# Six of eight inputs transposed by VectorE in 32 x 32 squares instead of by TensorE, and 87 steps of the filling reordered

**Profile.** How to read it: one execution, slowest core, us unless ns; L and a number is a source line. 1 busy time by engine, 2 the same in 40 slices (tenths; PEclk the granted TensorE clock), 3 DMA queues, 4 the chain that set the end, 5 groups by cost and what they waited for, 6 DMA issues and landing times.

```text
span 1029.2 us, 17632 instructions
## 1 busy us (share of the span) xinstructions
PE 1004.3 (98%) x6310; PEld 818.2 (79%) x6310; DVE 723.0 (70%) x1314; ACT 426.5 (41%) x929; POOL 566.2 (55%) x628
## 2 busy tenths in 40 slices
PE   8989799999999999999999999999999999999996
PEld 5578688888888888888888888888888888888885
DVE  6687666776677677777767767776777767686454
ACT  4765344334343433434344343433434433334342
POOL 4578655654746466374745646475564656565210
PEclk9999899999999999999999999999999999999998
DMA  8655112323222322423134232233223232222332
GB/s 253 204 194 175 62 39 64 104 83 83 82 73 83 97 68 83 113 92 63 52 92 111 75 82 87 63 98 84 73 81 83 64 85 58 82 78 88 92 110 76
DMA packets 78075, 95.98 MB, mean 93 GB/s; under 512 B 32672, under 2 KB 37408, under 8 KB 77988
## 3 DMA queue, kind: packets, MB, share of 16 engines
q1 hardware_dynamic: 77490, 94.77, 32.0%
q10 hardware_dynamic: 498, 0.08, 0.0%
HBM read 77.26 MB, written 11.27 MB: 86 GB/s over the span
## 4 chain that ended last, share of the span: by engine, by line
PE 87%; DVE 5%; issue 3%; ACT 2%; POOL 2%; DMA 0%; ACTq 0%; POOLq 0%; SPq 0%; DVEq 0%
PE gate_up L1048 14%; PE gate_up L1049 14%; PE bank L902 10%; PE bank L903 10%; PE bank L904 10%; PE down L1059 7%; PE down L1060 7%; PE bank L1008 5%; PE spectrum L902 1%; PE spectrum L903 1%; PE spectrum L904 1%; PE bank L974 1%; PE bank L983 1%; DVE tmp L809 1%; POOL acc L690 1%
## 5 line engine op out<-in xcount | busy, mean ns | idle before, releaser
L696 POOL TENSOR_TENSOR acc<-acc,tmp 128x256 f32<-128x256 f32 x160 | 123.5, 772 | 152.1 <-DVE tmp L809 140.9
L809 DVE TENSOR_TENSOR tmp<-spectrum,filt 128x512 f32<-128x512 f32 x256 | 173.1, 681 | 0.0
L661 ACT ACTIVATE hid<-gate_up,gate_scale 128x256 f32<-128x256 f32 x176 | 83.0, 471 | 216.9 <-PE gate_up L1049 215.6
L1048 PE MATMUL gate_up<-x2T_hi,wg_sb 128*128 128x256 f16 x704 | 165.0, 275 | 0.0
L1049 PE MATMUL gate_up<-x2T_lo,wg_sb 128*128 128x256 f16 x704 | 163.3, 273 | 0.0
L1049 PE MATMUL gate_up<-x2T_lo,wu_sb 128*128 128x256 f16 x704 | 163.3, 273 | 0.0
L1048 PE MATMUL gate_up<-x2T_hi,wu_sb 128*128 128x256 f16 x704 | 163.2, 273 | 0.0
L690 POOL TENSOR_TENSOR acc<-acc,tmp 128x512 f32<-128x512 f32 x96 | 126.5, 1318 | 54.7 <-DVE tmp L809 54.0
L902 PE MATMUL bank<-xT_hi,win_hi 128*128 128x512 f32 x360 | 149.0, 414 | 2.3 <-POOL win_lo L679 1.7
L1059 PE MATMUL down<-wd_sb,hid_hi 128*128 128x512 f32 x352 | 148.8, 423 | 0.4 <-DVE hid_lo L892 0.2
L903 PE MATMUL bank<-xT_lo,win_hi 128*128 128x512 f32 x360 | 142.8, 397 | 0.0
(11 more groups left out here) (159 smaller groups left out, 1907.5 us busy)
## 6 DMA issues: line engine op xcount, KB each, us to landing
wd_sb<-wd_scratch SPq DMA_DIRECT2D x176, 256.0 KB, 2.7
xstage<-in_x SPq DMA_DIRECT2D x32, 256.0 KB, 4.1
x<-in_x SPq DMA_DIRECT2D x28, 256.0 KB, 2.9
out<-x SPq DMA_DIRECT2D x28, 256.0 KB, 3.3
x<-in_win SPq DMA_DIRECT2D x12, 256.0 KB, 4.1
acc<-in_decay SPq DMA_DIRECT2D x4, 256.0 KB
x<-in_wout SPq DMA_DIRECT2D x4, 256.0 KB, 2.9
x2T_hi<-in_wu SPq DMA_DIRECT2D x4, 256.0 KB, 4.0
```

The costliest lines, as they stand in the source:

```text
L696: G.tensor_tensor(acc[:, i, 0, :], acc[:, i, 0, :], t[:, 1, :], ALU.subtract)
L809: TT(dst, spectrum[j % 2][:, :, :], k_part, ALU.mult).then_inc(made_done, 1)
L1048: mm(dst, w[:, kb, rows(q)], x2T_hi[:, kb, ts], start=kb == 0, stop=False)
```

**Timings so far.**

- timed, median of 3: 1030.18 us
- profiled execution, its own time: 1031.07 us
- its span in the trace: 1029.2 us
- busy: PE (TensorE): 1004.3 us, 98%
- busy: DVE (VectorE): 723.0 us, 70%
- busy: POOL (GpSimd): 566.2 us, 55%
- busy: ACT (ScalarE): 426.5 us, 41%
- PE busy in 0 to 75 us: 65.9 of 75 us
- PE busy in 75 to 100, 100 to 125, 125 to 150 us: 24.47, 19.66, 24.43 us
- granted clock there: 0.89, 0.86, 1.00
- PE busy in 150 to 1000 us: 849.8 of 850 us
- DVE busy in 600 to 800 us: 145.6 of 200 us
- DMA share of 16 queues, 150 to 1000 us: 0.20 to 0.42, mostly 0.3
- down weight block, 256 KB, issue to landing: 2.7 us (median of 176)
- block of x for the transposes, 256 KB: 4.1 us (median of 32)

**Reference program.**

```python
def attn(x):                                   # x: 512 x 512 of one sequence
    u = (x @ in_proj_w.T + in_proj_b).T        # 1536 channels
    uc = causal_conv_3_taps(u, short_w) + short_b
    x0, x1, v = split(uc, 3)
    k = filter_k(L, small sine MLP) * decay    # 512 channels x 512
    v = fftconv(v * x1, k) + (v * x1) * filter_bias
    return (v * x0).T @ out_proj_w.T + out_proj_b
def ffn(x):
    q = lambda y, wq, s: y @ ((wq - 128.0) * s[:, None]).T
    return q(silu(q(x, wq_gate, s_gate)) * q(x, wq_up, s_up), wq_down, s_down)
x = layernorm(x + attn(x))                     # x: 8 x 512 x 512
x = layernorm(x + ffn(x))                      # hidden 1408
```

**Modification.** Sequences 2 to 7 (BY_SQUARES) are no longer transposed by TensorE. Their blocks are loaded with a rearranged address pattern, 32 x 32 squares of x placed so that squares stand at their transposed positions, in pieces of 128 bytes; VectorE then turns each square, into the tile of the block before ("xturn", four of 128 x 512 a sequence, in beats 2 to 5 of the odd step before), and the split reads SBUF instead of PSUM in beats 7 to 10. The four loads of a sequence go to beats 1, 3, 5 and 7 of the even step before that (sequence 2 has all four in beat 10 of step 2), where all four stood in one beat. The residual of the last sequence is loaded on its own. Sequence 1 keeps its transposes, now in two beats, and GpSimd's product v1 waits for one more projection. Besides, a table FILLING, of the same kind as EMPTYING, puts 87 steps of the first part of the list behind other steps.

```diff
+BY_SQUARES = range(2, NSEQ)
+SQUARE = 32
...
-    if n == 1 and beat == 9:
-        steps += [("xt", 1, tb) for tb in range(TB)]
-    if beat in (9, 10) and n > 1 and n % 2 == 1 and n + 1 < HALVES:
+    if beat in (9, 10) and n % 2 == 1 and n + 1 < HALVES and (n + 1) // 2 not in BY_SQUARES:
         steps += [("xt", (n + 1) // 2, 2 * (beat - 9) + b) for b in range(2)]
...
+    following = (n + 1) // 2
+    if n % 2 == 1 and following in BY_SQUARES:
+        if beat in (2, 3, 4, 5):
+            steps += [("xturn", following, beat - 2)]
+        if beat in (7, 8, 9, 10):
+            steps += [("xsplit", following, beat - 7)]
...
-    if beat == 10 and n % 2 == 1 and n + 3 < HALVES:
-        steps += [("xload", (n + 3) // 2, tb) for tb in range(TB)]
+
+    if n % 2 == 0 and n // 2 + 1 in BY_SQUARES:
+        if n == 2 and beat == 10:
+            steps += [("xload", 2, kb) for kb in range(CB)]
+        elif n > 2 and beat in (1, 3, 5, 7):
+            steps += [("xload", n // 2 + 1, beat // 2)]
...
+FILLING = {
+    ("xsplit", 0, 1): [("xt", 0, 2), ("xsplit", 0, 2)],
...
+        ("acc", 0, 2, 2, 1), ("y", 0, 0)],
...
+    ("acc", 0, 1, 3, 1): [("mul", 0, 2, 3, 0), ("mul", 0, 2, 3, 1), ("code", 15)],
...
+    ("xsplit", 1, 1): [("z", 0, 2)],
+    ("acc", 1, 0, 1, 0): [("y", 0, 3)],
+    ("acc", 1, 0, 1, 1): [("conv", 2, 0, 0), ("mul", 1, 1, 1, 0), ("acc", 1, 1, 1, 0), ("mul", 1, 1, 1, 1),
+        ("acc", 1, 1, 1, 1)],
+    ("ip", 2, 1, 1): [("ip", 2, 0, 2), ("op", 0, 0)],
...
+    ("code", 32): [("stat", LN1, 0, 0)],
+    ("acc", 1, 2, 3, 1): [("vsplit", 2, 0), ("conv", 2, 1, 2), ("vsplit", 2, 1)],
+    ("x2t", 0, 0): [("mul", 1, 3, 3, 0), ("acc", 1, 3, 3, 0), ("mul", 1, 3, 3, 1), ("acc", 1, 3, 3, 1)],
...
+    ("acc", 2, 1, 1, 1): [("mul", 2, 1, 2, 0), ("acc", 2, 1, 2, 0), ("mul", 2, 1, 2, 1), ("acc", 2, 1, 2, 1)],
+    ("hmul", 0, 2): [("mul", 2, 2, 2, 0), ("acc", 2, 2, 2, 0)],
+    ("hhi", 0, 2): [("mul", 2, 2, 2, 1), ("acc", 2, 2, 2, 1)],
...
     ("acc", 15, 0, 3, 1): [("ln2", 12, 0), ("x2add", 12, 0)],
@@ -233,7 +294,7 @@
 
...
             at = next((k for k, s in enumerate(now) if s[0] == "mul"), len(now)) if n in (1, 2) else len(now)
             steps += now[:at] + setup_steps(n, beat) + now[at:]
-    return moved(steps, {**EMPTYING})
+    return moved(steps, {**FILLING, **EMPTYING})
...
+        turned = sb("turned", [P, L], F32)
...
+        def by_squares(s):
+
+            return min(max(s - BY_SQUARES[0], 0), len(BY_SQUARES))
+
+        def x_blocks(s):
+
+            return TB * by_squares(s) + s - by_squares(s)
+
+        def turned_block(kb):
+
+            return xstage[:, kb - 1, :] if kb else turned[:, :]
...
-                if s:
+                if s - 1 in BY_SQUARES:
+
+                    sp.wait_ge(x_lo_done, TB * by_squares(s - 1) + min(tb + 2, TB))
+                elif s:
                     sp.wait_ge(bank_ready, use["xt", s - 1, tb] + 1)
-                row = (s * TB + tb) * P
-                sp.dma_start(xstage[:, tb, :], x[row:row + P, :]).then_inc(x_in[tb], 16)
+                if s in BY_SQUARES:
+
+                    for a in range(P // SQUARE):
+                        at0 = tb * P + a * SQUARE
+                        src = x[s * L:(s + 1) * L, at0:at0 + SQUARE].rearrange("(b j) i -> j b i", j=SQUARE)
+                        dst = xstage[a * SQUARE:(a + 1) * SQUARE, tb, :].rearrange("j (b i) -> j b i", i=SQUARE)
+                        sp.dma_start(dst, src).then_inc(x_in[tb], 16)
+                else:
+                    row = (s * TB + tb) * P
+                    sp.dma_start(xstage[:, tb, :], x[row:row + P, :]).then_inc(x_in[tb], 16)
...
-                elif kind == "resload" and at[0] < HALVES - 2:
+                elif kind == "resload":
                     m, b = at
                     tb = pair_block(m, b)
+                    row = (m // 2 * TB + tb) * P
+                    if m >= HALVES - 2:
+                        sp.wait_ge(x_lo_done, TB * by_squares(NSEQ))
+                        sp.dma_start(xstage[:, tb, :], x[row:row + P, :]).then_inc(x_in[tb], 16)
+                        continue
                     if m >= 2:
...
-                    k = use["xt", s, tb]
-                    act.wait_ge(bank_ready, k + 1)
-                    src = bank_of(k).rearrange("p (c t) -> p c t", c=CB)
-                    A(xT_hi[:, :, rows(tb)], src, ACT.Copy).then_inc(x_hi_done, 1)
+                    if s in BY_SQUARES:
+                        act.wait_ge(x_turned, TB * by_squares(s) + tb + 1)
+                        act.wait_ge(bank_ready, use["ip", 2 * s - 1, 1, X0] + 1)
+                        A(xT_hi[:, tb, :], turned_block(tb), ACT.Copy).then_inc(x_hi_done, 1)
+                    else:
+                        k = use["xt", s, tb]
+                        act.wait_ge(bank_ready, k + 1)
+                        src = bank_of(k).rearrange("p (c t) -> p c t", c=CB)
+                        A(xT_hi[:, :, rows(tb)], src, ACT.Copy).then_inc(x_hi_done, 1)
...
-                        pool.wait_ge(bank_ready, use["xt", NSEQ - 1, tb] + 1)
+                        pool.wait_ge(x_in[tb], 16 * x_blocks(NSEQ) + 16)
...
+                elif kind == "xturn":
+                    s, kb = at
+                    dve.wait_ge(x_in[kb], 16 * x_blocks(s + 1))
+                    done = TB * by_squares(s) + kb
+                    if kb:
+
+                        dve.wait_ge(x_turned, done)
+                    elif s > BY_SQUARES[0]:
+                        dve.wait_ge(x_lo_done, done - TB + 1)
+                    Vv.transpose(turned_block(kb), xstage[:, kb, :]).then_inc(x_turned, 1)
...
+                    dve.wait_ge(x_hi_done, TB * s + tb + 1)
+                    if s in BY_SQUARES:
+                        TT(xT_lo[:, tb, :], turned_block(tb), f32(xT_hi[:, tb, :]), ALU.subtract).then_inc(x_lo_done, 1)
+                        continue
                     k = use["xt", s, tb]
-                    dve.wait_ge(x_hi_done, TB * s + tb + 1)
                     src = bank_of(k).rearrange("p (c t) -> p c t", c=CB)
                     TT(xT_lo[:, :, rows(tb)], src, f32(xT_hi[:, :, rows(tb)]), ALU.subtract).then_inc(bank_read[bank_index[k]], 1)
...
-                        pe.wait_ge(*read_of(use["xt", n // 2, TB - 1]))
+                        if n // 2 in BY_SQUARES:
+                            pe.wait_ge(x_lo_done, TB * by_squares(n // 2) + TB)
+                        else:
+                            pe.wait_ge(*read_of(use["xt", n // 2, TB - 1]))
```

More of the change, by code:

```diff
@@ L191, in setup_steps @@
     return steps + [("code", k) for k in range(max(first, 0), min(after, NCODE))]
+FILLING = {
+    ("xsplit", 0, 1): [("xt", 0, 2), ("xsplit", 0, 2)],
+    ("warm", 2, 4): [("ip", 0, 0, 0)],
+    ("ip", 0, 1, 1): [("ip", 0, 0, 2)],
+    ("spec", 2, 1): [("conv", 0, 0, 2)],
+    ("acc", 0, 0, 0, 1): [("conv", 0, 1, 2), ("code", 6), ("spec", 3, 1)],
+    ("mul", 0, 1, 2, 0): [("conv", 1, 0, 0)],
+    ("acc", 0, 1, 2, 1): [("conv", 1, 0, 1), ("v1", 1, 0), ("mul", 0, 0, 3, 0), ("acc", 0, 0, 3, 0), ("mul", 0, 0, 3, 1),
+        ("acc", 0, 0, 3, 1), ("conv", 1, 1, 0), ("mul", 0, 2, 2, 0), ("acc", 0, 2, 2, 0), ("mul", 0, 2, 2, 1),
+        ("acc", 0, 2, 2, 1), ("y", 0, 0)],
+    ("conv", 1, 1, 1): [("fw", 0, 2)],
+    ("iv", 0, 1): [("code", 12), ("y", 0, 1), ("z", 0, 0)],
+    ("acc", 0, 1, 3, 0): [("conv", 1, 0, 2)],
+    ("acc", 0, 1, 3, 1): [("mul", 0, 2, 3, 0), ("mul", 0, 2, 3, 1), ("code", 15)],
+    ("z", 0, 1): [("code", 16)],
+    ("xt", 1, 1): [("code", 19)],
+    ("xsplit", 1, 0): [("code", 20)],
+    ("xsplit", 1, 1): [("z", 0, 2)],
[3 more added lines that the diff above has]
+    ("ip", 2, 1, 1): [("ip", 2, 0, 2), ("op", 0, 0)],
+    ("mul", 1, 1, 3, 1): [("conv", 2, 1, 1), ("conv", 2, 1, 0)],
+    ("conv", 2, 0, 2): [("v1", 2, 1)],
+    ("code", 32): [("stat", LN1, 0, 0)],
+    ("acc", 1, 2, 3, 1): [("vsplit", 2, 0), ("conv", 2, 1, 2), ("vsplit", 2, 1)],
+    ("x2t", 0, 0): [("mul", 1, 3, 3, 0), ("acc", 1, 3, 3, 0), ("mul", 1, 3, 3, 1), ("acc", 1, 3, 3, 1)],
+    ("acc", 2, 0, 1, 1): [("gu", 0, 0), ("gu", 0, 1)],
+    ("acc", 2, 0, 3, 1): [("gu", 0, 2)],
+    ("acc", 2, 1, 1, 1): [("mul", 2, 1, 2, 0), ("acc", 2, 1, 2, 0), ("mul", 2, 1, 2, 1), ("acc", 2, 1, 2, 1)],
+    ("hmul", 0, 2): [("mul", 2, 2, 2, 0), ("acc", 2, 2, 2, 0)],
+    ("hhi", 0, 2): [("mul", 2, 2, 2, 1), ("acc", 2, 2, 2, 1)],
+    ("iv", 2, 1): [("gu", 0, 4)],
+    ("hhi", 0, 3): [("ip", 3, 0, 2)],
+    ("resload", 1, 1): [("mul", 2, 2, 3, 0)],
+    ("resid", 1, 1): [("conv", 3, 0, 2), ("iv", 2, 2)],
+    ("conv", 3, 1, 2): [("gu", 0, 6)],
+    ("dn", 0, 4): [("y", 2, 2)],
+    ("acc", 2, 3, 3, 1): [("op", 1, 1), ("ln1", 1, 1)],
+    ("silu", 0, 9): [("tv", 3, 1), ("dn", 0, 8)],
+    ("acc", 3, 0, 0, 0): [("vsplit", 3, 1)],
+    ("acc", 3, 0, 0, 1): [("gu", 0, 10)],
+    ("hlo", 0, 9): [("ip", 4, 0, 0), ("dn", 0, 9), ("conv", 4, 0, 0)],
+    ("iv", 2, 3): [("gu", 1, 0)],
```

(13 more changed lines are left out.)

**Forecast.** The prediction took TensorE to bound the kernel from 150 to 1000 us. From 1030.2 us it subtracted 10.8 us for removed transposes and 7 us for the filling, giving 1012.4 us; it predicted 1012 us, range 1004 to 1021 us.

**Effect.** New time over old: 0.9824, so faster.

The changed kernel took 1011.52 us, the median of 4 runs (1010.67 to 1012.76), beside 1030.09 us (1028.64 to 1031.47) of the kernel before on the same chip: the ratio is 0.9824, 95% interval 0.9809 to 0.9838, or 18.6 us less. The profiled execution took 1010.81 us, its span in the trace is 1009.0 us.

What follows compares the result with a forecast made beforehand.

Steps and rivals of the forecast that it cites:

- TensorE bounds the kernel, so what leaves it leaves the time: 150 to 1000 us: TensorE busy 849.8 of 850 us; removing 12 pairs of eight transposes, 0.90 us each, gives 10.8 us.
- As long as no other engine takes its place: Condition on the transpose gain: 24 added turns cost VectorE 16 us, about 2.7 us per odd step; 54 of 200 us free.
- The filling gives about 7 us: First 150 us, TensorE idle 15.7 us: FILLING closes most of the 5.21 us normalisation wait and some slow stretch, about 7 us.
- Some of the slow stretch of the clock comes back: Behind the first normalisation's wait, products run at 1.2 GHz; FILLING recovers some of this, counted within the about 7 us.
- A turn costs 0.68 us: On VectorE, each added turn of 128 x 512 costs what a product of that shape does, 0.68 us; 16 us in all.
- A piece of 128 bytes costs 68 ns and the loads nearly fill the queues: Loads of x, 49,152 pieces at the queue's mean: one block takes 8.7 us of all 16 queues, instead of landing after 4.1 us.
- The down weights still arrive in time: Asked for about three beats ahead, they should arrive; if 24 blocks each delayed TensorE 1 us and filling gained nothing, 1043 us.

**Why the prediction was right, and where its terms were off.**

The main cause of the 18.6 us (1030.09 to 1011.52 us, forecast 1012) is that TensorE, which was busy for all of the time from 150 to 800 us, has 96 transposes less to do, and that in the filling (the first 150 us) it gets its work sooner and keeps its higher clock. Two experiments split it: with the squares and without the reordering the kernel took 1021.16 us, 8.9 us less than before; with the reordering and without the squares 1019.20 us, 10.9 us less.

- **TensorE bounds the kernel, so what leaves it leaves the time: right.** Twelve pairs of transposes were priced at 0.90 us each, 10.8 us. With the squares alone 7.5 us are won behind the first activation of half 0, and 3.0 us more of TensorE's time from 150 to 800 us are free but idle, 10.5 us together.
- **As long as no other engine takes its place: only partly seen.** The sum took the whole 10.8 us, since VectorE had 54 of 200 us free. About 3 us came back as short waits. With almost nothing left to do in 20 of the 24 turns the kernel took 1009.68 us instead of 1011.52; TensorE's idle time from 150 to 800 us fell from 2.9 to 1.7 us, and its wait for the last tap of a convolution, in the whole run, from 2.0 to 0.5 us. So the turns account for about 1.2 us; about 1 us more is a wait for the DMA that transposes x2, and the cause of that and of the rest is open. A share of free time did not show this: VectorE is idle for 2.1 us just ahead of the late tap, and what a turn delays is a small operation of a normalisation, for which ScalarE waits before it can do its part of the convolution.
- **The filling gives about 7 us: the mis-sized term, it gave 10.9 us.** The gap of 5.21 us ahead of the first transposes of x2 shrank to 0.93 us, as forecast. What was left out is a second gap, 3.4 us near 71 us, and the work between the gaps: from the first transposes of sequence 1 to those of x2 the old order needs 42.2 us (76.75 to 118.99) and the new one 36.7 us (72.57 to 109.24). GpSimd was idle for 4.7 us of the stretch from 75 to 100 us and is now idle for 0.9 us. In all, TensorE was idle for 15.6 us of the first 150 us (the forecast counted 15.7; the busy times of the profile give 15.6) and is idle for 8.0 us with the reordering alone.
- **Some of the slow stretch of the clock comes back: right, and it is about 3 us.** With the order as before and the two gaps filled with products of zeros, the clock stayed at 2.4 GHz and the kernel took 1027.21 us, 2.8 us less. What is left of the gain, 8 us, is put down to work brought forward, in line with the 7.6 us of idle time that went. With only the first 12 entries of the reordering, those for sequence 0, it was 1028.92 us, 1.1 us less: the first gap came back as waits of 0.9 and 2.3 us by 80 us, and of 4.3 us won at 72 us, 1.8 us were left at 117 us, so the later entries are needed.
- **A turn costs 0.68 us: right,** it took 0.70 us, though the trace of the kernel before has no turn and the price was that of a product of the same shape. The Trainium skill, "VectorE: DVE Perf Modes", section "The three transpose paths", says that VectorE transposes only within blocks of 32 x 32. The kernel is built for that, with the DMA putting the squares in place; no run here tried a larger block.
- **A piece of 128 bytes costs 68 ns and the loads nearly fill the queues: wrong by five times.** The mean of a queue in which 52% of the packets have 2,048 bytes was taken for a small one. In the DMA records of the changed kernel's trace a packet of 128 bytes takes 13 ns (median of 49,152) and one of 2,048 bytes 84 ns; on the page the queue's share rose from 32.0 to 35.3%, 429 us of queue time (0.353 x 16 x 1009.0 less 0.320 x 16 x 1029.2) for 47,808 more packets, the removed large ones deducted. The Trainium skill, "DMA: Bandwidth & Descriptors", section "Why small descriptors are slow", gives a fixed cost of about 3 cycles to each packet of a 32-byte path; by it the estimate is 7 cycles for 4 at 128 bytes and 67 for 64 at 2,048, so 1.7 times as much per byte. The trace agrees roughly: the records have 636 us for the 6.3 MB of small pieces, 0.10 ns per byte, and 4155 us for 77.9 MB in large ones, 0.053 ns, 1.9 times as much; by the medians of single packets it is 2.5 times.
- **The down weights still arrive in time: right,** and more so than argued. Their median landing stayed at 2.7 us, and with all four loads of a sequence in one beat the kernel took 1010.43 us.

That the total came within 0.5 us of the forecast is luck: one term was 3.9 us too small (7 for 10.9), the other 1.9 us too large (10.8 for 8.9), and the two parts together gave 1.2 us less than their sum, which the intervals do not tell from nothing.

**What to carry to other kernels.**

Where TensorE is busy for all of a long stretch, price its removed instructions by their spacing in the timeline, and then look for the operations of other engines that TensorE waits for first, and follow what those wait for back through the engines: new work placed ahead of any operation on that chain gives part of the gain back, even where its engine has idle time just before the last one. Price a small DMA packet by its size and not by the queue's mean. In the filling of a pipeline count every gap of the bounding engine and the idle time of the engines that feed it between the gaps; work moved into the first gap alone won 1 us of 11.

**What the runs showed of the hardware.**

- TensorE's clock fell to 1.2 GHz beside idle times of 3.4 and 5.2 us in the filling, and did not fall when products of zeros stood there. The low stretches were 6.8 us long in the trace of the kernel before, but 3.4 us in that of the kernel with the first 12 entries of the reordering alone, from about 80 us on beside waits of 0.9 and 2.3 us and from 117 us on beside one of 5.2 us; with the squares alone the second was 3.4 us behind the same wait of 5.2 us. Their length differs between executions of one kernel too: in 25 executions of the kernel before the mean granted clock was 0.990 to 0.995, and the eight with 0.990 have a median of 1031.6 us, the four with 0.994 or more one of 1029.2 us. Without the two stretches of 6.8 us the kernel took only 2.8 us less, as TensorE then waits longer for other engines. The Trainium skill, "TensorE: Matmul & The Clock Gate", section "What's actually happening", states that the clock has these two levels and that activity decides between them; every trace here agrees, with 0.50 and 1.00 in the granted clock.
- 49,152 additional DMA packets of 128 bytes, beside 2,560 fewer of 2,048 bytes, raised the queue's share by 3.3 points, and 64 KB of them land after 2.9 us (2.5 us when all 16 transfers of a sequence are issued together).
- A turn of 128 x 512 numbers of 4 bytes in squares of 32 x 32 on VectorE took 0.70 us, and one of 128 x 32 took 0.20 us.
